# Pre-LN attention and FFN on one core: where the softmax division of the 128-key units runs

### What does this kernel compute?

```python
def attn(x, W_qkv, b_qkv, W_out, b_out):
    q, k, v = split(x @ W_qkv + b_qkv, 3)          # then 16 heads of 16
    coef = einsum('bhqd,bhkd->bhqk', q_h, k_h) / scale
    coef = where(causal, coef, -inf)
    attn = softmax(coef, axis=-1)
    att = einsum('bhqk,bhkd->bhqd', attn, v_h)     # heads merged
    return att @ W_out + b_out

def ffn(x, wq_gate, s_gate, wq_up, s_up, wq_down, s_down):
    # _qlinear: weights are (wq - 128) * scale, hidden size 704
    return _qlinear(silu(_qlinear(x, wq_gate, s_gate)) * _qlinear(x, wq_up, s_up), wq_down, s_down)

x = x + attn(layernorm(x), ...)
x = x + ffn(layernorm(x), ...)
```

### What was edited?

For the 16 units of 128 keys, the multiplication of the exponentials by the reciprocal of their sums is done by four ScalarE instructions, one per head, at the end of the part of slot n+6 that holds the exponentials, where VectorE had four instructions in slot n+5. A second semaphore tells the transposing DMA that such a unit is ready. All other units stay on VectorE.

```diff
@@ sync engine
             def transpose_probs(m):
                 if m >= XQ:
                     sp.wait_ge(unit_done, m + 1 - XQ)
-                sp.wait_ge(probs_ready, m + 1)
+                if unit(m)[3] == 0:
+                    sp.wait_ge(small_probs_ready, small0[m + 1])
+                else:
+                    sp.wait_ge(probs_ready, m + 1 - small0[m + 1])
@@ ScalarE
+            def divide_by_sum(m):
+
+                act.wait_ge(recip_done, m + 1)
+                for h in range(GH):
+                    v = unit_heads(m)[:, h, :]
+                    done = nc.scalar.activation(v, v, ACT.Copy, scale=rtotal[:, m % U, h:h + 1])
+                done.then_inc(small_probs_ready, 1)
+
@@ ScalarE, slot n
                 if 0 <= n - LAG_EXP < N:
                     exponentials(n - LAG_EXP)
+                done = n - LAG_SUM - 1
+                if 0 <= done < N and unit(done)[3] == 0:
+                    divide_by_sum(done)
@@ VectorE, slot n
-                if has_old:
+                if has_old and unit(old)[3] > 0:
                     divide_by_sum(old, (0, 1))
...
-                if has_old:
+                if has_old and unit(old)[3] > 0:
                     divide_by_sum(old, (2, 3))
```

More of the change, by code:

```diff
@@ L197, in preln_attention_ffn @@
         probs_ready = sem("probs_ready")
+        small_probs_ready = sem("small_probs_ready")
         in_probsT = [sem(f"in_probsT{i}") for i in range(XQ)]
```

### What does the profiler show before the change?

The page is one execution under the profiler, slowest core; times in us unless marked ns, Lnnn a source line. Parts: engine busy times, 40 slices in busy tenths (PEclk is TensorE's granted clock), DMA queues, the critical chain, the costliest instruction groups (busy, mean ns, idle before and its releaser), DMA issues.

```text
span 363.3 us, 6562 instructions
## 1 busy us (share of the span) xinstructions
PE 241.2 (66%) x2050; PEld 169.8 (47%) x2064; DVE 320.7 (88%) x1523; ACT 265.8 (73%) x475; POOL 15.2 (4%) x22
## 2 busy tenths in 40 slices
PE   0645454646249675948768785678587855679996
PEld 0312122424116564736546674456355644557874
DVE  5656999999998999998997999999989999993642
ACT  1499999985998987749989887857979678253220
POOL 6010000000100000001000000000000000000000
PEclk9975656675666998789969896999799989899999
DMA  6700044463444443424234443443545335443000
GB/s 185 266 20 1 18 81 80 81 117 71 91 74 83 80 80 63 91 48 104 55 62 79 110 80 70 94 102 61 73 73 103 72 60 101 94 82 76 0 31 29
DMA packets 93155, 28.55 MB, mean 79 GB/s; under 512 B 85888, under 2 KB 92608, under 8 KB 93120
## 3 DMA queue, kind: packets, MB, share of 16 engines
q1 hardware_dynamic: 92096, 27.87, 37.3%
q10 hardware_dynamic: 1024, 0.27, 0.4%
HBM read 4.00 MB, written 2.10 MB: 17 GB/s over the span
## 4 chain that ended last, share of the span: by engine, by line
DVE 54%; ACT 22%; PE 16%; issue 4%; DMA 1%; POOL 0%; SPq 0%; ACTq 0%; DVEq 0%
DVE folded_sum L596 12%; DVE probs L609 9%; DVE probs L587 8%; ACT probs L353 7%; PE ps_f L815 6%; PE ps_y L828 5%; DVE fold_b L573 3%; DVE hid L623 3%; DVE top L581 3%; ACT xn L374 3%; DVE gated L617 3%; ACT probs L361 3%; ACT centred L366 2%; DVE fold_c L576 2%; DVE stats L455 2%
## 5 line engine op out<-in xcount | busy, mean ns | idle before, releaser
L783 PE MATMUL ps_s<-k_alone,q_dense 128*128 128x128 bf16 (+3 forms) x254 | 69.9, 353 | 64.4 <-ACT probs L353 63.0
L353 ACT CAST probs<-ps_s 128x512 bf16<-128x512 f32 (+1 forms) x176 | 85.4, 559 | 33.9 <-PE ps_s L786 27.2
L361 ACT ACTIVATE probs<-probs 128x512 bf16<-128x512 bf16 (+1 forms) x64 | 82.0, 1281 | 6.2 <-DVE probs L587 5.7
L596 DVE SCALAR_TENSOR_TENSOR folded_sum<-probs 128x64 bf16<-128x64 bf16 (+3 forms) x256 | 67.3, 316 | 2.4 <-ACT probs L361 2.4
L783 PEld LDWEIGHTS ps_s<-k_alone,q_dense 128*128 128x128 bf16 x256 | 26.7, 110 | 91.2 <-ACT probs L353 80.0
L609 DVE TENSOR_SCALAR probs<-probs,rtotal 128x128 bf16<-128x128 bf16 (+3 forms) x256 | 64.2, 292 | 0.0
L815 PE MATMUL ps_f<-x1T,wg 128*128 128x256 bf16 (+1 forms) x288 | 42.9, 289 | 28.3 <-DVE hid L623 28.2
L828 PE MATMUL ps_y<-wd_i,hid 128*128 128x256 f32 (+1 forms) x192 | 56.6, 424 | 0.0
L587 DVE TENSOR_SCALAR probs<-probs,top 128x512 bf16<-128x512 bf16 (+2 forms) x192 | 47.9, 310 | 0.0
L815 PEld LDWEIGHTS ps_f<-x1T,wg 128*128 128x128 bf16 (+1 forms) x288 | 27.5, 105 | 40.5 <-DVE hid L623 34.4
L786 PE MATMUL ps_s<-mask,ident 128*128 128x128 bf16 x192 | 45.4, 246 | 0.3 <-issue 0.2
(11 more groups left out here) (89 smaller groups left out, 316.7 us busy)
## 6 DMA issues: line engine op xcount, KB each, us to landing
out<-y_out SPq DMA_DIRECT2D x8, 256.0 KB, 2.8
k_alone<-k_dense SPq DMA_DIRECT2D x64, 16.0 KB, 1.8
probsT<-probs SPq DMA_TRANSPOSE x64, 3.7
x_sb<-in_x SPq DMA_DIRECT2D x1, 768.0 KB, 8.9
wg_i<-in_wq_gate SPq DMA_DIRECT2D x1, 704.0 KB, 8.7
wu_i<-in_wq_up SPq DMA_DIRECT2D x1, 704.0 KB, 8.3
wd_i<-in_wq_down SPq DMA_DIRECT2D x1, 640.0 KB, 8.3
wqkv<-in_w_qkv SPq DMA_DIRECT2D x1, 384.0 KB, 6.4
```

Of the source, the lines that this page charges most:

```text
L353: nc.scalar.copy(unit_cols(m)[:, w * i:w * (i + 1)], ps_s[:, k % RING, 0:w]).then_inc(scores_out, 1)
L361: nc.scalar.activation(unit_cols(m), unit_cols(m), ACT.Exp, scale=SCALE).then_inc(exp_done, 1)
L596: done = nc.vector.scalar_tensor_tensor(folded_sum[:, h, 0:w], v[:, 0:w], 1.0, v[:, w:2 * w], ALU.mult, ALU.add, accum_out=total[:, m % U, ...
L783: done = nc.tensor.matmul(bank[:, w * j:w * (j + 1)], q_dense[:, b % 2, h // 8, P * qt:P * qt + P], k_alone[:, b % 2, h, 0:w], start=(qt > ...
```

### What were the times without the change?

| | |
|---|---|
| time before, median of 3 runs | 366.61 us (365.11 to 366.79) |
| profiled execution, its own time | 365.08 us |
| span of its records | 363.3 us |
| VectorE (DVE) busy | 320.7 us, 88% |
| ScalarE (ACT) busy | 265.8 us, 73% |
| TensorE matmuls (PE) busy | 241.2 us, 66% |
| chain that ended last, by engine | DVE 54%, ACT 22%, PE 16%, issue 4% |
| L609, division by the sum | 256 instructions, 64.2 us |
| L390, maximum subtracted on ScalarE, 128-key units | 64 instructions, 20.9 us |

### What was predicted before the run?

VectorE was taken to bound most of the kernel, ScalarE and TensorE carrying the chain at each sequence's first two divisions. The terms -5.2 + 1.2 + 1.5 + 1.2 = -1.3 us gave 365.3 us, range 361.8 to 369.8 us.

### What happened to the run time?

Slower: a run takes 1.9% more time than it did.

The kernel with the change takes 373.69 us, median of 4 runs (372.64 to 374.53), beside 366.70 us before (365.11 to 368.68). The ratio is 1.0189, 95% interval 1.0148 to 1.0230: about 7 us slower. The profiled execution took 372.64 us, its span is 370.8 us, 7.5 us more than before. TensorE's granted clock doesn't account for it: it was 0.833 in this execution, and five runs of the kernel before at 0.831 took 365.8 to 366.1 us.

What follows compares the result with a forecast made beforehand.

Steps and rivals of the forecast that it cites:

- the second division of each sequence: With the third division, where ScalarE falling behind can take the lead from VectorE: an estimated 1.2 us added in all.
- the first division of each sequence: ScalarE's early slots: about 1.2 us added in the first sequence, about 0.5 us in each later one, 1.5 us together.
- the saving: VectorE freed of 0.65 us per 128-key unit, counting on the chain for two units of each sequence: 5.2 us less.
- The room for the last two divisions: Slots where VectorE carries the chain: ScalarE has 1.9 us free in 15 us of the VectorE-bound stretch.
- The later transposition: It starts later, but TensorE wants its result two slots after the division: given no cost.
- The way to the other side: ScalarE limits slots 6 to 8 of every sequence: 9.4 us cost against 5.2 us gained, 370.8 us; slower overall given 0.28.

### Why was the prediction wrong?

It forecast 365.3 us, slightly faster, with 369.8 us as the upper bound; the kernel took 373.7 us.

**The main cause.** The change puts four ScalarE instructions, 1.17 us a unit, into slots 6 and 8 of every sequence, where ScalarE has little or no room. Take in each sequence the stretch from ScalarE's subtraction of the maximum in slot 5 to that in slot 9. These four stretches, 67.6 us before, grew to 74.5 us: +7.0 of the 7.5 us that the span grew. ScalarE had been busy 88% of their first halves (slots 5 to 7) and 99.6% of their second halves (33.31 of 33.44 us). With the same ScalarE work writing to a tile that nobody reads, and nothing of the unit delayed, the ratio was that of the change, 1.0193 against 1.0189. Without that work, with VectorE's saving alone, it was 0.9918.

**The mis-sized steps: first, the second division of each sequence.** The prediction priced the first division of each sequence, in slot 6, at 1.2 us in the first sequence and about 0.5 us in each other one, 2.7 us together. Measured in the half stretches around it: 1.16, 0.86, 0.33 and -0.18 us, 2.2 us together. The sum was sound. The single values of the last two sequences are not: their half stretches differ by 0.6 to 0.7 us between kernels that have the same ScalarE work in them (8.45 us before and 7.71 us with only the last two units of each sequence moved, in the fourth). For the second division (slot 8) and the third together it took 1.2 us in all. Measured, the second alone costs 1.16, 1.16, 1.32 and 1.15 us, 4.8 us together: the full price, in every sequence. The reasoning was that VectorE holds the lead there, so that ScalarE's added time counts only where ScalarE falls behind; yet the prediction also placed the first two units where ScalarE and TensorE carry the chain. The chain before shows how thin that lead was: it passed from ScalarE to VectorE in slot 8 of the first sequence at a bias addition that had to await ScalarE's copy.

```profile
56.96 0.49 ACT q_dense L338
57.48 0.35 DVE q_dense L550
```

This chain names VectorE though both were full: from slot 7 to slot 9, over all four sequences, VectorE was busy 32.18 and ScalarE 33.31 of 33.44 us. Whoever led the chain, ScalarE had 0.13 us free where four times 1.17 us were added.

**Second, the saving: overstated, and then not kept.** The prediction counted 5.2 us, two units of each sequence in full. With VectorE's work removed and nothing put on ScalarE the kernel gained 3.0 us (2.0 to 4.0). It was right that the first two units of each sequence save nothing: the stretches of slots 5 to 9 were 67.4 us long without their division and 67.6 us with it. In the change even the 3.0 us are gone: outside these stretches the span grew by 0.5 us. This is the larger part of the miss. The prediction allowed the stretches up to 3.9 us (2.7 and the 1.2 for the later divisions) where they grew by 7.0, and took off 5.2 us where the rest grew by 0.5: 3.1 and 5.7 us of the 8.8 us between its forecast and the growth of the span. The chain of the kernel with the change in the later slots of the third sequence shows what stands there:

```profile
218.65 1.27 ACT probs L402 x4
219.92 0.38 ACT probs L357
220.30 0.05 issue
220.34 0.34 PE ps_s L798
220.68 0.06 PE ps_s L801
220.74 0.44 PE ps_x L748 x4
221.17 1.43 PE ps_f L830 x12
222.60 1.06 PE ps_y L843 x4
```

The moved division (L402) holds the next copy of scores (L357), the copy holds TensorE's scores, and the FFN's products wait behind them in TensorE's order. Before, VectorE carried the same slots: from 203.8 to 224.7 us the chain names nothing else. With the same work placed behind those copies and nothing delayed the ratio was 1.0086 against 1.0193 ahead of them. So the place ahead of the copies is shown to cost some 4 us (2 to 6); it is not shown how, as a higher granted clock came with it (0.837 to 0.842 in eight of ten runs, against 0.828 to 0.834). Why the two halves of the change lose 3.2 us more together than apart (+5.4 us for the first two units, -1.7 us for the last two) is argued, not shown: ScalarE leaves slot 8 late, and the later divisions then meet a ScalarE that has not caught up.

**The room for the last two divisions** was judged rightly, though what they save was not: moved alone, they left the kernel 0.5% faster (ratio 0.9914 to 0.9994), about 1.7 us and at the edge of the noise. So the idle time of ScalarE in the VectorE-bound stretch was real; that it was lost because ScalarE arrived late is the argument above.

**The later transposition** was given nothing, and rightly: with the delay but only one column of ScalarE work the ratio was 0.9936, beside 0.9918 with no delay. It is not free without end: with the divisions moved further down, behind the next slot's copies, the kernel took 380.8 us, and the score copies waited 15.1 us for transpositions; with the same work in that place and no unit delayed it took 369.3 us.

**The way to the other side was named, but too low.** The prediction put ScalarE as the limit through slots 6 to 8, eight units at 1.18 us, less 5.2 us of saving: 370.8 us, which its own range (to 369.8 us) left out. Of the 9.4 us the change shows 7.0 us, and of the 5.2 us nothing.

**Busy shares of the whole span.** The Trainium skill, Perfetto Trace Analysis, Identifying the Most-Contended Engine, takes the engine of highest occupancy first; the same page of the Trainium skill says under Optimizing Scalar/DVE Operations that "if DVE is saturated, offloading some work to Scalar (or even GPSIMD) may make sense". By whole spans this kernel asks for just that, with VectorE at 88% and ScalarE at 73%, and it became 1.9% slower. Its section Optimization Strategy, of the Trainium skill too, notes that the most contended engine can change over time. This trace agrees: between slots 7 and 9 of each sequence ScalarE was the fuller one, 99.6% to 96%.

### What carries over to other kernels?

Before moving work from the busiest engine, read the receiving engine's busy share in the slots that will receive it, not over the span, and treat two engines that are both nearly full there as both on the path, whatever the chain names. Take the share over stretches short enough: over slots 5 to 9 ScalarE was busy 94%, over slots 7 to 9 it was 99.6%, and there the added work cost its full price. Move only the units whose receiving slots have room: here the last two of each sequence gained 0.5%, hardly clear of the noise, and the first two lost 1.5%. Put added work behind the instructions that free buffers for another engine, and check first how long its own consumer can wait: in this kernel 1.7 us more was too much.

### What did the runs show of the hardware?

A multiplication of 128x128 bfloat16 by a per-partition scale costs ScalarE 1.17 us for four on the chain (each 388 to 427 ns, overlapping), and cost VectorE 0.65 us: moving sixteen times four of them made 18.2 us of ScalarE time out of 7.5 us less busy time on VectorE. The Trainium skill, ScalarE: Activation LUTs, What ACT_TABLE_LOAD costs, gives 280 ns + 0.833 ns per element for an instruction with a per-partition bias, and the same 93 ns for each per-partition operand, whichever it is; back to back, 93 ns overlap. Worked out from the page, that is an estimate of 387 ns alone and 294 ns each in a row, 1.17 us for four. The trace agrees, with 388 ns for the shortest and 1.16 to 1.17 us for four where ScalarE holds the chain on both sides.
